# An exclusive recurrence in the first attention of a four-part transformer kernel, with clips and decay rows on GpSimd

### What is the reference?

```python
def _bi_wkv(r, k, v, w, u, time_emb):            # k = v = a side input, the same for all four parts
    tf = sigmoid(sum(time_emb, -1))[:, None, None]
    decay = exp(-exp(w))[None, :] * (0.5 + 0.5 * tf[:, :, 0])
    ek = exp(minimum(kf, 30.0)); ekv = ek * vf
    # forward scan: a = a * decay + ekv_t; b = b * decay + ek_t  -> nf, df; the same in reverse -> nb, db
    euk = exp(minimum(u + kf, 30.0))
    num = nf + nb - ekv + euk * vf
    den = df + db - ek + euk
    return sigmoid(r) * (num / maximum(den, 1e-08)) * (0.8 + 0.2 * tf)

def _L0_attn_ref(x, W, g1, g2, g3):
    w = (x @ W.T)  # split into 16 heads of 16
    q = rms_norm(w, g1); k = rms_norm(w, g2); v = rms_norm(w, g3)
    att = einsum('bhid,bhjd->bhij', q, k) / 4
    score = softmax(att, -1) + softmax(att, -2)
    return einsum('bhij,bhjd->bihd', score, v) @ W

x = x + L0_attn(wkv_0(x)); x = x + L0_ffn(wkv_1(x)); x = x + L1_attn(wkv_2(x)); x = x + L1_ffn(wkv_3(x))
```

### What was edited?

Values of the first attention stay in the tile kp, where the normalisation writes them (they were multiplied by their gain into vt by GpSimd's v_rows); the gain is now applied in ScalarE's copy of the turned output (gcol, column 3). The backward scan becomes exclusive: it adds the element after the current one and then multiplies by the decay, so it no longer holds the current element, and the subtraction of ek from mid goes. ek and ekv get a column of zeros between the batches for it. In steps 1 to 9 GpSimd clips mid (exp(u+k)) and spreads the decays into DT; it also clips ek for batches 1 to 3. In the other steps VectorE clips mid with a tensor_scalar and ScalarE spreads the decays, as before. ScalarE computes vf for batches 1 to 3. Step 1 is summed by the DMA transfers too. The projection, normalisation, turning and gating of each batch have tables of slots of their own, and the sum of squares is one slot ahead of the normalisation. The sums rsum and rrec are stored in another order. One wait ahead of the load of the last weights goes.

```diff
-        ek = sb("ek", [P, N])
+        ek = sb("ek", [P, N + B + 1])
         vf = sb("vf", [P, N])
-        ekv = sb("ekv", [P, N])
+        ekv = sb("ekv", [P, N + B + 1])
...
+        def padded(b, shift=0):
+            return slice(b * (SEG + 1) + 1 + shift, b * (SEG + 1) + 1 + shift + SEG)
...
-        EARLY = 2
-        WKV0 = {4 * i: EARLY + i for i in range(PAIRS)}
+        EARLY = 1
+        WKV0 = {4 * i: 2 + i for i in range(PAIRS)}
         WKV1 = {-18: 10, -12: 11, -6: 12, -2: 13, 2: 14, 5: 15}
+        POOLED = range(1, 2 + len(WKV0))
+        def same_kind(n):
+            return len([m for m in range(n + 1) if (m in POOLED) == (n in POOLED)])
...
+        GATED0 = (None, 2, 7, 15)
+        PROJ0 = (None, 2, 8, 16)
+        RMS0 = (None, 3, 9, 17)
+        NORMED0 = (None, 4, 10, 18)
+        TURN0 = (None, 5, 11, 19)
+        COPY0 = (None, 6, 12, 20)
+        LOW0 = (None, 6, 13, 21)
+        TURN_Y0 = (14, 22, 30, 37)
+        PROJ_OUT0 = (15, 23, 31, 38)
+        RESIDUAL0 = (16, 24, 32, 40)
...
-            def v_rows(b):
-                pool.wait_ge(S["k0_done"], b + 1)
-                if b >= 2:
-                    pool.wait_ge(S["pv0_done"], CH * (b - 1))
-                nc.gpsimd.tensor_tensor(vt[:, b % 2, :, 0:D], kp[:, b % 2, 0:TT * H, 0:D],
-                                        gains[:, 2, None, :].broadcast_to([P, TT * H, D]),
-                                        ALU.mult).then_inc(S["v0_done"], 1)
+            def clip_and_rows(n):
+                l, b, r = wkv_at(n)
+                pool.wait_ge(S["prep_done"], 2 * (n + 1))
+                nc.gpsimd.tensor_scalar(mid[:, r, 0], mid[:, r, 0], EXP30, None, ALU.min).then_inc(S["m_pool"], 1)
+                if n >= 2:
+                    pool.wait_ge(S["scan_done"], 4 * (n - 1))
+                if n == 1:
+                    pool.wait_ge(S["decay_ready"], 1 + LAYERS)
+                nc.gpsimd.tensor_copy(DT[n % 2][:, 0:SEG].rearrange("p (h t) -> p h t", t=T)[:, :, 1:T],
+                                      dec[:, l, b, :, None].broadcast_to([P, HALF, T - 1])).then_inc(S["rows_pool"], 1)
...
-            pool.wait_ge(S["gains_done"], 1)
-            v_rows(0)
+            nc.gpsimd.memset(vt[:, :, :, D:2 * D], 1.0).then_inc(S["v_ones"], 1)
+            for b in range(1, B):
+                pool.wait_ge(S["ek_raw"], b + 1)
+                nc.gpsimd.tensor_scalar(ek[:, padded(b)], ek[:, padded(b)], EXP30, None, ALU.min).then_inc(S["ek_clipped"], 1)
+            clip_and_rows(1)
+            clip_and_rows(2)
+            wkv(1)
             for p in range(B * PAIRS):
-                if p % PAIRS == 4 and p // PAIRS + 1 < B:
-                    v_rows(p // PAIRS + 1)
                 for n in steps0(p, 0):
                     wkv(n)
+                    if n + 1 in POOLED:
+                        clip_and_rows(n + 1)
...
+                if n in POOLED:
+                    return
                 if n == 0:
                     act.wait_ge(S["decay_ready"], 1 + LAYERS)
                 if n >= 2:
                     act.wait_ge(S["scan_done"], 4 * (n - 1))
+                    act.wait_ge(S["rows_pool"], len(POOLED))
                 nc.scalar.activation(DT[n % 2][:, 0:SEG].rearrange("p (h t) -> p h t", t=T)[:, :, 1:T],
                                      dec[:, l, b, :, None].broadcast_to([P, HALF, T - 1]),
-                                     ACT.Copy).then_inc(S["prep_done"], 1)
+                                     ACT.Copy).then_inc(S["rows_act"], 1)
...
+            for b in range(1, B):
+                nc.scalar.activation(vf[:, seg(b)], kT[:, seg(b)], ACT.Copy, scale=fb[:, b:b + 1]).then_inc(S["vf_done"], 1)
...
+            square0(0)
             rms(0)
-            wkv(1)
             act.wait_ge(S["gains_done"], 1)
             kT_copy(0)
             for p in range(SLOTS0):
                 b, j = divmod(p, PAIRS)
+                if p == 2:
+                    wkv(1)
...
                 if l == 0:
                     dve.wait_ge(S["ek_raw"], b + 1)
-                    dve.wait_ge(S["decay_ready"], 1)
-                    link(nc.vector.tensor_scalar(vf[:, seg(b)], kT[:, seg(b)], fb[:, b:b + 1], None, ALU.mult))
-                    link(nc.vector.tensor_scalar(ek[:, seg(b)], ek[:, seg(b)], EXP30, None, ALU.min))
-                    nc.vector.tensor_tensor(ekv[:, seg(b)], ek[:, seg(b)], vf[:, seg(b)],
+                    if b == 0:
+                        dve.wait_ge(S["decay_ready"], 1)
+                        link(nc.vector.tensor_scalar(vf[:, seg(b)], kT[:, seg(b)], fb[:, b:b + 1], None, ALU.mult))
+                    else:
+                        dve.wait_ge(S["vf_done"], b)
+                    if b == 0:
+                        link(nc.vector.tensor_scalar(ek[:, padded(b)], ek[:, padded(b)], EXP30, None, ALU.min))
+                    else:
+                        dve.wait_ge(S["ek_clipped"], b)
+                    nc.vector.tensor_tensor(ekv[:, padded(b)], ek[:, padded(b)], vf[:, seg(b)],
                                             ALU.mult).then_inc(S["ekv_done"], 1)
-                dve.wait_ge(S["prep_done"], 3 * (n + 1))
-                nc.vector.scalar_tensor_tensor(mid[:, r, 0], mid[:, r, 0], EXP30, ek[:, seg(b)], ALU.min,
-                                               ALU.subtract).then_inc(S["m_done"], 1)
-                dve.wait_ge(S["m_done"], n + 1)
+                if n in POOLED:
+                    dve.wait_ge(S["m_pool"], same_kind(n))
+                    dve.wait_ge(S["rows_pool"], same_kind(n))
+                else:
+                    dve.wait_ge(S["prep_done"], 2 * (n + 1))
+                    nc.vector.tensor_scalar(mid[:, r, 0], mid[:, r, 0], EXP30, None, ALU.min).then_inc(S["m_done"], 1)
+                    dve.wait_ge(S["rows_act"], same_kind(n))
+                    dve.wait_ge(S["m_done"], same_kind(n))
                 nc.vector.tensor_tensor(mid[:, r, 1], mid[:, r, 0], vf[:, seg(b)], ALU.mult).then_inc(S["mv_done"], 1)
+                if n == 0:
+                    dve.wait_ge(S["ek_edge"], 2)
                 if n >= RING:
                     dve.wait_ge(S["gate_ready"], n + 1 - RING)
                 dve.wait_ge(S["ekv_done"], b + 1)
...
             def ahead(n, i):
                 l, b, r = wkv_at(n)
                 src = (ek, ekv)[i]
-                nc.vector.tensor_tensor_scan(fwd[:, r, i], DT[n % 2][:, 0:SEG], src[:, seg(b)], 0.0, ALU.mult,
+                nc.vector.tensor_tensor_scan(fwd[:, r, i], DT[n % 2][:, 0:SEG], src[:, padded(b)], 0.0, ALU.mult,
                                              ALU.add).then_inc(S["scan_done"], 1)
             def behind(n, i):
                 l, b, r = wkv_at(n)
                 src = (ek, ekv)[i]
-                nc.vector.tensor_tensor_scan(bwd[:, r, i][:, ::-1], DT[n % 2][:, 1:SEG + 1][:, ::-1],
-                                             src[:, seg(b)][:, ::-1], 0.0, ALU.mult,
-                                             ALU.add).then_inc(S["scan_done"], 1)
+                nc.vector.tensor_tensor_scan(bwd[:, r, i][:, ::-1], src[:, padded(b, 1)][:, ::-1],
+                                             DT[n % 2][:, 1:SEG + 1][:, ::-1], 0.0, ALU.add,
...
+            def squares(b):
                 dve.wait_ge(S["sq0_done"], b + 1)
                 nc.vector.tensor_reduce(ss[:], sq.rearrange("p (h d) -> p h d", d=D), AX, ALU.add).then_inc(S["ss0_done"], 1)
+            def normed(b):
...
             inputs(1)
-            ahead(1, 0)
+            for i in range(2):
+                ahead(1, i)
+            squares(0)
             behind(1, 0)
             normed(0)
-            summed(1, 0, "den_early")
-            ahead(1, 1)
             behind(1, 1)
+            inputs(2)
             low_parts(0)
-            summed(1, 1, "num_early")
-            gate(1)
...
+                    dve.wait_ge(S["ktr0_done"], b + 1)
+                rows = kp[:, b % 2, 0:TT * H].rearrange("p (v h) e -> p v h e", v=TT)[:, :, 4 * c:4 * c + 4, :]
                 nc.vector.tensor_tensor(rows[:, :, :, D:2 * D], rows[:, :, :, 0:D],
-                                        rrec[:, q % 4].rearrange("p g v -> p v g")[:, :, :, None]
-                                        .broadcast_to([P, TT, 4, D]), ALU.mult).then_inc(S["vcols_done"], 1)
+                                        rrec[:, q % 4, :, :, None].broadcast_to([P, TT, 4, D]),
+                                        ALU.mult).then_inc(S["vcols_done"], 1)
...
-                if j == 0 and b + 1 < B:
-                    gated(0, b + 1)
-                if j == 2 and b + 1 < B:
-                    normed(b + 1)
-                if j == 0 and b >= 2:
-                    residual("out0_done", b - 1, 0, b - 2)
+                if p == 2:
+                    gate(1)
                 for n in steps0(p, 7):
                     gate(n)
+                for bb in due(GATED0, p):
+                    gated(0, bb)
+                for bb in due(RESIDUAL0, p):
```

(82 more changed lines are left out.)

22 lines of the change are left out of this document (7 added, 15 removed).

### What did one profiled run look like?

One profiled execution on the slowest core, in us unless ns is written; L12 is line 12 of the kernel. 1 busy time (PEld: TensorE's weight loads), 2 busy tenths in 40 slices (PEclk: granted clock), 3 DMA queues, 4 the chain that ended last, 5 costly groups with the idle time before them and its releaser, 6 DMA issues.

```text
span 413.3 us, 5215 instructions
## 1 busy us (share of the span) xinstructions
PE 269.6 (65%) x1862; PEld 153.0 (37%) x1867; DVE 296.4 (72%) x536; ACT 208.4 (50%) x422; POOL 39.1 (9%) x61
## 2 busy tenths in 40 slices
PE   0143747538538647536966787978999797975655
PEld 0122313314314324214422244545555554543533
DVE  3998999799798985874598789775426626256861
ACT  5715695775875955353142328506337154332621
POOL 3110120110120113000010100100000000000000
PEclk9999755958958868986675589879558599696985
DMA  6100235236334352005023515391000000000001
GB/s 232 60 0 1 53 57 95 52 75 163 69 69 85 63 102 40 1 1 101 2 51 66 107 32 101 66 263 31 2 0 2 0 2 0 2 0 2 25 25 52
DMA packets 8089, 22.22 MB, mean 54 GB/s; under 512 B 1536, under 2 KB 2944, under 8 KB 7680
## 3 DMA queue, kind: packets, MB, share of 16 engines
q0 software_dynamic: 4032, 14.68, 18.8%
q1 hardware_dynamic: 4032, 7.21, 5.2%
HBM read 6.16 MB, written 1.05 MB: 17 GB/s over the span
## 4 chain that ended last, share of the span: by engine, by line
PE 37%; DVE 35%; issue 11%; ACT 11%; DMA 5%; POOL 0%; DVEq 0%; ACTq 0%; POOLq 0%
DVE fwd L656 5%; PE PS L1222 5%; PE PM L1105 4%; PE PM L1166 4%; PE PS L1112 3%; PE PO L1238 3%; DVE kp L885 3%; PE PM L1053 3%; DMA fwd<-bwd 3%; ACT E L498 3%; PE PM L1175 2%; DMA fwd<-mid 2%; DVE bwd L662 2%; PE PS L1284 2%; DVE rsum L759 2%
## 5 line engine op out<-in xcount | busy, mean ns | idle before, releaser
L885 DVE TENSOR_REDUCE kp<-PS 128x2 f32<-128x256 f32 x64 | 32.3, 551 | 19.6 <-PE PS L1199 19.5
L576 ACT ACTIVATE E<-PS 128x384 f32<-128x384 f32 x64 | 27.8, 488 | 31.7 <-PE PS L1222 31.7
L1112 PE MATMUL PS<-identb 128*128 128x512 bf16 x86 | 32.6, 469 | 15.4 <-ACT E L576 8.4
L498 ACT ACTIVATE E<-PS,negc,escale 128x256 f32<-128x256 f32 x64 | 35.2, 567 | 6.9 <-PE PS L1067 6.9
L1080 PE MATMUL PO<-E,vt 128*32 128x256 f32 x256 | 25.3, 533 | 12.5 <-DVE ytok L787 8.9
L1088 PE MATMUL PO<-ident,yc 128*128 128x128 f32 x64 | 17.8, 369 | 22.9 <-ACT yc L473 22.8
L1053 PE MATMUL PM<-ident,kp 128*128 128x128 f32 x128 | 23.3, 341 | 13.2 <-DVE kp L702 7.6
L490 ACT ACTIVATE E<-PS,negc,escale 128x1024 f32<-128x1024 f32 x16 | 19.2, 1201 | 19.7 <-PE PS L1067 19.7
L1041 PE MATMUL PM<-w,sg 128*128 128x256 f32 x32 | 12.4, 555 | 21.1 <-DVE sg L689 21.1
L1053 PEld LDWEIGHTS PM<-ident,kp 128*128 128x128 f32 x128 | 18.6, 176 | 18.0 <-issue 9.0
L1067 PE MATMUL PS<-TP 32*128 32x256 f16 x256 | 19.6, 327 | 8.5 <-DVE TP L714 6.1
(11 more groups left out here) (179 smaller groups left out, 611.0 us busy)
## 6 DMA issues: line engine op xcount, KB each, us to landing
fwd<-mid POOLq DMA_DIRECT2D x14, 512.0 KB, 4.5
fwd<-bwd POOLq DMA_DIRECT2D x14, 512.0 KB, 4.5
kT<-in_kT SPq DMA_DIRECT2D x4, 256.0 KB, 4.4
xT<-in_xT SPq DMA_DIRECT2D x4, 256.0 KB, 5.6
G<-in_attn SPq DMA_DIRECT2D x1, 1024.0 KB, 4.9
ek<-in_w SPq DMA_DIRECT2D x1, 1024.0 KB, 5.1
ekv<-in_w SPq DMA_DIRECT2D x1, 1024.0 KB, 9.7
out<-mid SPq DMA_DIRECT2D x8, 128.0 KB, 1.7
```

Of the source, the lines that this page charges most:

```text
L498: nc.scalar.activation(E[:, p % 4, i, v * T:(v + 1) * T], PS[:, 2 + i, v * T:(v + 1) * T], ACT.Exp, bias=negc[:], scale=escale[:], accum_o ...
L576: nc.scalar.activation(E[:, p % 4, i, 0:384], PS[:, i, 0:384], ACT.Exp, scale=QSCALE).then_inc(S["e1_done"], 1)
L885: nc.vector.tensor_reduce(kp[:, b % 2, u * H + 2 * j:u * H + 2 * j + 2, D], PS[:, at0:at0 + 2, lo:hi], AX, ALU.max, negate=True).then_inc( ...
L1112: nc.tensor.matmul(bank, identb[:], identb[:, None, :].broadcast_to([P, 4, P]), start=True, stop=True)
```

### What were the times without the change?

| | before |
|---|---|
| median time, us | 414.3 |
| profiled execution, us | 415.11 |
| span of the profiled execution, us | 413.3 |
| mean granted TensorE clock | 0.782 |
| TensorE busy, us | 269.6 (65%) |
| VectorE busy, us | 296.4 (72%) |
| ScalarE busy, us | 208.4 (50%) |
| GpSimd busy, us | 39.1 (9%) |
| chain that ended last | TensorE 37%, VectorE 35%, issue 11%, ScalarE 11%, DMA 5% |

### What happened to the run time?

The edit cost 1.5% of the run time.

The changed kernel takes 421.17 us (median of 11 runs, 418.85 to 424.22) against 414.84 us for the kernel before (10 runs beside it): the ratio is 1.0154, 95% interval 1.0115 to 1.0193, about 6 us slower. The profiled execution took 418.95 us with a span of 417.2 us, so it is one of the shorter ones.

A forecast was written before the change was run, and what follows sets the result against it. VectorE was taken to bound the first attention. About 19 us removed, 2 to 4 us hidden and 12 us given back were summed to some 10 us less: 404 us, range 395 to 412, 0.58 chance of over 2% faster.

The forecast's parts named there:

- some 19 us of work and waits would go: Whole kernel: subtraction, clips, step 1's additions, v_rows collisions and squares' waits leave VectorE, about 19 us removed.
- 12 us of it coming back as delays by GpSimd: Some 21 added GpSimd operations reading SBUF, six in ten delaying VectorE, plus stalls near the first attention's end: 12 us.
- the 2 to 4 us of hidden waits: Term of the sum counted as 2 to 4 us hidden, beside about 19 us removed and 12 us given back.
- the new slots should take 2 to 4 us from waits: First attention: squares one slot ahead of normalisation, and new slots, save 2 to 4 us, as of the squares' 3.5.
- VectorE's own time counts nearly in full: First attention, 80 to 120 us: VectorE, busy 36.52 of 40 us, bounds it, so its removed work shortens the kernel.
- the gain of 3 to 4 us from step 1's additions: Ahead of the loop: step 1's four additions leave the stretch, saving 3 to 4 us, one having been stretched.
- 0.2 us shorter behind the first attention: Behind the first attention work is not shortened except by 0.2 us a step.
- 0.8 us for one with a single input: GpSimd's added operations: one with a single input estimated at 0.8 us, from 1.60 us for one with two inputs.
- collisions in the loop, some 7 us: Six in ten of some 21 GpSimd operations delay VectorE by their length: about 10 us, 3 of it before the loop.
- Such a wait had been put at 1 to 2 us: Near the first attention's end GpSimd waits for accumulating transfers before clipping: 1 to 2 us of stall likely.
- GpSimd's multiplication of the values (v_rows) gone: GpSimd's v_rows, 1.60 us, stretched a 0.68 us VectorE operation to 2.24; two or three collisions give 3 to 4 us.

### Why was the prediction wrong?

The forecast was 404 us, 10 us faster, because VectorE was 91% busy from 80 to 120 us, in the loop of the first attention, and some 19 us of work and waits would go, 12 us of it coming back as delays by GpSimd. The kernel became 6 us slower (421.17 us). The sum itself does not come out either: the terms named as removed make 14 to 16 us, and 19 is reached only with the 2 to 4 us of hidden waits, which are then added once more. Added up once, the terms give some 6 to 7 us less, not 10.

**Main cause: the new slots of batches 2 and 3.** Each batch is prepared in fixed slots while the batch before it is worked on, and the change moved most of this preparation one slot ahead for batches 2 and 3. That put VectorE's two low parts (the second, low-order 16-bit parts of the queries and keys, 1.28 us each) at the head of an odd slot, ahead of the row sum of the slot before (VectorE's sum over that slot's exponentials), and made them wait there for ScalarE's copies of the turned queries and keys. In batches 2 and 3 the row sum then started 4.7 us after its exponentials were ready (in batch 2 at 92.89 us, ready at 88.16). By the kernel's waits, the values' product of that slot and through it later exponentials stand behind that row sum. With the old slots of batches 2 and 3 alone the changed kernel took 413.75 us instead of 421.17 (7.2 us by the ratios); with the turning, copies and low parts alone back, 415.40 (5.6 us). The other half of the slots (gating, projection, squares) gave 0.9 us, not apart from nothing, and the projection alone none. Where in the loop the time comes back is less clear than that it does: with the turning, copies and low parts back, the third eight slots took 29.8 us instead of 34.7, but the second eight 31.6 in both, although the row sum came sooner there too.

**The step that failed was "the new slots should take 2 to 4 us from waits".** Instead of a gain of 2 to 4 us, those of batches 2 and 3 cost 7.2. The prediction had no row for the gain beyond the squares' waiting time of 3.5 us, and it did not ask what stands behind each moved operation in its engine's list. An operation that comes too early in a list that is worked in order does not only wait, it holds all that follows it. A new wait for the copies came up, 8.0 us in the loop where there had been none. The waits for the squares of batches 2 and 3 did fall, from 3.5 to 2.3 us, but batch 1, which is prepared in the first eight slots in an order of its own, now waits 3.45 us for its squares and 1.79 for its copies, neither of which it did before; those eight slots grew from 27.9 to 31.8 us. No run put batch 1 back, so its share of the loss is not measured.

**"VectorE's own time counts nearly in full" did not hold.** VectorE's busy time fell by 10.4 us over the kernel (296.4 to 286.0), but the loop grew by 7.6 us: what left VectorE's work came back as waits. Before the change none of VectorE's waits between the first and the last row sum was above 0.7 us except the two for the squares (1.76 and 1.71 us), and the copies were ready when it came to the low parts. It is the slots and not the relief that brought the waits for the copies: with GpSimd's new work given back to VectorE and ScalarE and the new slots kept, 7.0 of the 8.0 us were still there; with GpSimd's work kept and the old slots for batches 2 and 3, 3.3 were left, nearly all batch 1's. With those old slots the relief did show, where it was expected: the second and third eight slots took 30.1 us each, against 31.4 and 32.4 before the change.

**Ahead of the loop the gain of 3 to 4 us from step 1's additions did not show.** The first row sum started at 42.00 us, as before (42.02). The subtraction became a clip with a tensor_scalar, which the forecast counted as 0.2 us shorter behind the first attention and not at all in step 0; there it took 4.76 us, beside GpSimd's fills. The same clip written with two inputs took 0.68 us, the loop started 4.0 us sooner, about the gain that had been forecast, and the kernel took 2.7 us less (418.37 us). That fills could hold VectorE up was in no term of the sum. No run moved the fills themselves.

**GpSimd's operations were under-sized, and what they cost came in another form.** The estimate was 0.8 us for one with a single input. The clips of mid took 1.57 us on the mean, those of ek 1.67, the copies of decays 0.68. The prediction feared collisions in the loop, some 7 us. These are small there: the four kinds of scans, for example, have means of 1.22 to 1.25 us up to 190 us, against 1.20 to 1.22 before. Instead GpSimd was late: 5.9 us of VectorE's waiting, in three steps, 0.97, 2.37 and 2.60 us, because GpSimd first waits for an accumulating transfer (about 4.4 us), issues the next (0.9 us) and then needs 2.1 us for clip and rows. Such a wait had been put at 1 to 2 us. With all this work given back the kernel took 418.88 us, 2.8 us less. Ahead of the loop the collisions did come: additions of 0.69 us took 1.00 and 0.92, scans of 1.2 us up to 1.63.

**What was right:** with GpSimd's multiplication of the values (v_rows) gone, the mean of VectorE's product for the gate G fell from 994 to 704 ns. And with the old slots, GpSimd's share undone and the two-input clip, the kernel took 410.93 us, 1.2% less than before (interval 0.56 to 1.79%). So the exclusive scan, the values in place and step 1's transfers are worth something, about half of the 10 us forecast. Why not more is read from the traces only: in that kernel the first row sum starts 5.2 us sooner than before the change, but the first eight slots take 34.0 us (36.79 to 70.75) instead of 27.9 (42.02 to 69.95). Step 1 is summed by two transfers now, and batch 1's gating stands in slot 2, not 0. No run moved that back, so it stays open how much of those 6 us it causes.

The Trainium skill, "SBUF — State Buffer", section "Who interferes with whom", says that a VectorE instruction in a mode that uses both port pairs contends with GpSimd and that one with two SBUF inputs contends with a GpSimd instruction that reads, not with one that only writes. The two forms of the clip beside the same fills, 4.76 and 0.68 us, agree, if the form with one input runs in such a mode, which no trace names. The section also says that the loser is blocked for the whole instruction of the other; here the clip was held over four fills in a row, from 8.42 to 12.90 us, so for a chain of GpSimd instructions the measurement goes further.

### What carries over to other kernels?

When operations are moved ahead in an engine's list, look at which of them will then come before their input is ready, and what stands behind them: an operation that waits for another engine belongs behind the work that is ready (here the row sum), even if that makes it a slot later. Split a change of many tables by halves; the chain of waits pointed at a projection and at a transfer, and undoing either gave nothing. When an operation is rewritten into a shorter form, check what other engine runs beside it at that place, above all in a stretch with one chain and no slack.

### What did the hardware show that was not expected?

A tensor_scalar of VectorE on 128x512 float32 that takes 0.43 us elsewhere (step 10) took 4.76 us beside four fills of GpSimd (1.80, 1.80, 0.20 and 1.37 us), ending only behind the last; an operation with two tile inputs beside the same fills took its usual 0.68 us. On GpSimd a clip with one input cost 1.48 us on 128x512 (median; 1.57 on the mean), nearly as much as a product with two inputs (1.60), while a copy of 128x510 cost 0.61 us (median). The Trainium skill, "GPSIMD Engine Reference", section "4.1 Engine selection", calls operations with one input roughly line-rate. Beside VectorE's own 0.43 us for such a clip, GpSimd's copy is not far off, and its clip, more than three times as long, does not agree.
